# Mixture-of-experts stage: silu and gate product written back into PSUM, high part made by ScalarE, loads and preparation jobs placed anew

### What does this kernel compute?

```python
def _L0_ffn_ref(x, router_w, router_b, w1, b1, w2, b2, sw1, sb1, sw2, sb2):
    xf = x.reshape(-1, d_)
    probs = jax.nn.softmax(xf @ router_w + router_b, axis=-1)
    tw, ti = jax.lax.top_k(probs, K)
    tw = tw / jnp.sum(tw, axis=-1, keepdims=True)

    def body(acc, p):
        W1, B1, W2, B2, e = p
        h = jax.nn.silu(xf @ W1 + B1) @ W2 + B2
        cw = jnp.sum(jnp.where(ti == e, tw, 0.0), axis=-1)
        return (acc + cw[:, None] * h, None)
    routed, _ = jax.lax.scan(body, jnp.zeros_like(xf), (w1, b1, w2, b2, jnp.arange(w1.shape[0])))

    def shared_mlp(W1, B1, W2, B2):
        return jax.nn.silu(xf @ W1 + B1) @ W2 + B2
    shared = jnp.sum(jax.vmap(shared_mlp)(sw1, sb1, sw2, sb2), axis=0)
    return (routed + shared).reshape(b_, s_, d_)
```

### What was edited?

- The gate product and the silu of the block are written back to the hidden block's own PSUM banks; `sil` and `gf` are gone, and `yT` has a buffer of its own.
- ScalarE makes the high part `gh` from PSUM, behind the weight block that it makes three ahead; VectorE makes only the gate product and the low part, both with a PSUM operand.
- `hidden(u)` may write its banks once `g_split` of block u-2 is done, where it waited for that block's silu before.
- SyncE asks for the next group of weights three blocks earlier in its own order.
- The turning of the routing weights is one block later, the X jobs begin two blocks later, and the sums of F two blocks earlier than before; the last F piece is finished inside the loop.

```diff
--- before.py
+++ after.py
@@ -941,12 +941,11 @@
         wh, wl = sb("wh", [P, NW, WBLK], F32R), sb("wl", [P, NW, WBLK], F32R)
         zeros = sb("zeros", [P, CH], F32R)
         xh, xl = sb("xh", [P, KT, NT], F32R), sb("xl", [P, KT, NT], F32R)
-        sil, gf = sb("sil", [P, 2, NT]), sb("gf", [P, 2, NT])
+        yT = sb("yT", [P, KT, NT])
         gh, gl = sb("gh", [P, 2, NT], F32R), sb("gl", [P, 2, NT], F32R)
         gate = sb("gate", [P, NG, NT])
 
         z = gate[:, :, :].rearrange("p g c -> p (g c)")[:, 0:ALL * DIM].rearrange("p (t d) -> p t d", d=DIM)
-        yT = sil
         rwh, rwl = sb("rwh", [P, KT, EXPERTS], F32R), sb("rwl", [P, KT, EXPERTS], F32R)
         b2 = sb("b2", [EXPERTS, DIM])
         sb2 = sb("sb2", [P, KT])
@@ -976,11 +975,12 @@
 
         R = SHARED_BLOCKS
         XPARTS = 10
-        XJOB0 = R + 6
+        TURN_W = 5
+        XJOB0 = R + 8
         XSPREAD = XJOB0 + 6
-        FSUM = XSPREAD + 2
+        FSUM = XJOB0 + 4
         FSCALE = FSUM + F.SUMS
-        FROUND = FSCALE + 1
+        FROUND = FSCALE + 2
 
         def raw_of(u):
             i = u % WGRP
@@ -992,6 +992,9 @@
             b = 2 * (u % 2)
             flat = ps[:, :, :].rearrange("p b c -> p (b c)")[:, b * CH:b * CH + 2 * (CH + 1)]
             return flat.rearrange("p (h c) -> p h c", h=2)[:, :, 0:MID]
+
+        def halves(t):
+            return t.rearrange("p (h c) -> p h c", h=2)
 
         def out_bank(d, half):
             return ps[:, OUT, d * HALF:(d + 1) * HALF] if half == 0 else ps[:, OUT + 1 + d, 0:NT - HALF]
@@ -1017,9 +1020,11 @@
                     sp.dma_start(gate[i * EH:(i + 1) * EH, s, :], cw_rows[2 * q + i, :].partition_broadcast(EH)).then_inc(gate_in[s], 16)
 
             for u in range(BLOCKS):
-                g = u // WGRP + NRAW - 1
-                if u % WGRP == 0 and u and g < BLOCKS // WGRP:
-                    sp.wait_ge(w_split, u)
+
+                v = u + AHEAD
+                g = v // WGRP + NRAW - 1
+                if v % WGRP == 0 and g < BLOCKS // WGRP:
+                    sp.wait_ge(w_split, v)
                     load_moe_weights(sp, A, raws[g % NRAW][:, :], g, raw_in[g % NRAW])
                 if u == R - 3:
                     sp.wait_ge(cwf_kept, 2)
@@ -1074,18 +1079,17 @@
                 high(u)
             for u in range(BLOCKS):
                 act.wait_ge(hid_done, u + 1)
-                src = hid(u)
-                if u < R:
-                    if u >= 2:
-                        act.wait_ge(g_split, u - 1)
-                    dst, bias = gf, S.col("sb1")[:, u:u + 1]
-                else:
-                    if u >= R + 2:
-                        act.wait_ge(gate_done, u - R - 1)
-                    dst, bias = sil, S.col("b1")[:, u - R:u - R + 1]
-                act.activation(dst[:, u % 2, :].rearrange("p (h c) -> p h c", h=2), src, ACT.Silu, bias=bias).then_inc(silu_done, 1)
+                bias = S.col("sb1")[:, u:u + 1] if u < R else S.col("b1")[:, u - R:u - R + 1]
+                act.activation(hid(u), hid(u), ACT.Silu, bias=bias).then_inc(silu_done, 1)
                 if u + AHEAD < BLOCKS:
                     high(u + AHEAD)
+                if u < R:
+                    act.wait_ge(silu_done, u + 1)
+                else:
+                    act.wait_ge(gate_done, u - R + 1)
+                if u >= 2:
+                    act.wait_ge(out_done, u - 1)
+                act.activation(halves(gh[:, u % 2, :]), hid(u), ACT.Copy).then_inc(high_done, 1)
                 if XJOB0 <= u < XJOB0 + len(X.jobs):
                     X.act_job(act, u - XJOB0, ps[:, ROUTE, :])
                 if 2 <= u < 2 + XPARTS:
@@ -1103,13 +1107,12 @@
                 if u == 1:
                     act.wait_ge(shifted, 1)
                     act.activation(pr[:, :, :], lg[:, :, :], ACT.Exp).then_inc(exped, 1)
-                if u == 4:
+                if u == TURN_W:
                     act.wait_ge(cw_turned, 1)
                     act.activation(cwf[:, 0:OWN], ps[0:EXPERTS, ROUTE, :], ACT.Copy).then_inc(cwf_kept, 1)
-                if u == 5:
+                if u == TURN_W + 1:
                     act.wait_ge(cw_turned, 2)
                     act.activation(cwf[:, OWN:NT], ps[0:EXPERTS, ROUTE, 0:2], ACT.Copy).then_inc(cwf_kept, 1)
-            F.act_finish(act, F.PIECES - 1)
             act.wait_ge(out_done, BLOCKS)
             act.wait_ge(sb2_made, 1)
             for d in range(KT):
@@ -1157,19 +1160,13 @@
                     dve.tensor_tensor(rep[:, :, :], pr[:, :, :], over(s5[:, :]), ALU.mult).then_inc(cw_ready, 1)
 
             for u in range(BLOCKS):
-                dve.wait_ge(silu_done, u + 1)
                 if u >= R:
                     q = u - R
+                    dve.wait_ge(silu_done, u + 1)
                     dve.wait_ge(gate_in[q % NG], 32 * (q // NG + 1))
-                    if q >= 1:
-                        dve.wait_ge(g_split, u - 1)
-                    dve.tensor_tensor(gf[:, u % 2, :], sil[:, u % 2, :], gate[:, q % NG, :], ALU.mult).then_inc(gate_done, 1)
-                    dve.wait_ge(gate_done, q + 1)
-                if u >= 2:
-                    dve.wait_ge(out_done, u - 1)
-                dve.tensor_copy(gh[:, u % 2, :], gf[:, u % 2, :]).then_inc(high_done, 1)
+                    dve.tensor_tensor(hid(u), hid(u), halves(gate[:, q % NG, :]), ALU.mult).then_inc(gate_done, 1)
                 dve.wait_ge(high_done, u + 1)
-                dve.tensor_tensor(gl[:, u % 2, :], gf[:, u % 2, :], gh[:, u % 2, :].bitcast(F32), ALU.subtract).then_inc(g_split, 1)
+                dve.tensor_tensor(halves(gl[:, u % 2, :]), hid(u), halves(gh[:, u % 2, :]).bitcast(F32), ALU.subtract).then_inc(g_split, 1)
                 if u < 3:
                     route(u)
                 if XJOB0 <= u < XJOB0 + len(X.jobs):
@@ -1179,7 +1176,7 @@
                 at = u - FROUND - 1
                 if at >= 0 and at % 2 == 0 and at // 2 < F.PIECES:
                     F.dve_clamp(dve, at // 2)
-                if u == FSCALE:
+                if u == FSCALE + 1:
                     F.dve_scale(dve, ps[:, ROUTE, :])
             dve.wait_ge(out_done, BLOCKS)
             for d in range(KT):
@@ -1198,7 +1195,7 @@
             def hidden(u):
                 pe.wait_ge(w_split, u + 1)
                 if u >= 2:
-                    pe.wait_ge(silu_done, u - 1)
+                    pe.wait_ge(g_split, u - 1)
                 elif u == 0:
                     pe.wait_ge(x_lo, 3)
                 s = u % NW
```

### What does the profiler show before the change?

One profiled execution on the slowest core, in us unless ns is written; L12 is line 12 of the kernel. 1 busy time (PEld: TensorE's weight loads), 2 busy tenths in 40 slices (PEclk: granted clock), 3 DMA queues, 4 the chain that ended last, 5 costly groups with the idle time before them and its releaser, 6 DMA issues. The chain is left out here.

```text
span 569.1 us, 8919 instructions; the slowest of 8 cores (558.0 to 569.1 us)
## 1 busy us (share of the span) xinstructions
PE 468.2 (82%) x3325; PEld 436.2 (77%) x3325; DVE 394.3 (69%) x781; ACT 263.8 (46%) x523; POOL 148.8 (26%) x235
## 2 busy tenths in 40 slices
PE   0499799999999999999849699988879779973724
PEld 0398698999999999999738698988879657752712
DVE  2823577667676767676765779769979766756766
ACT  1422454555555555545326345243337447743642
POOL 0401111131113111011014668269825020000002
PEclk9998999999999999999977899989989968996756
DMA  7500032101000000000035065954453000000001
GB/s 180 193 1 0 1 123 74 29 2 47 0 29 2 29 2 9 1 10 2 2 93 209 3 168 145 310 134 143 138 148 87 1 0 1 2 1 1 0 1 37
DMA packets 13777, 33.51 MB, mean 59 GB/s; under 512 B 1805, under 2 KB 5863, under 8 KB 12071
## 3 DMA queue, kind: packets, MB, share of 16 engines
q1 hardware_dynamic: 12704, 30.93, 18.4%
q10 hardware_dynamic: 1031, 2.02, 1.2%
HBM read 32.28 MB, written 0.66 MB: 58 GB/s over the span
## 5 line engine op out<-in xcount | busy, mean ns | idle before, releaser
L405 POOL COPY x_p<-x_p 128x26 f32<-128x26 f32 x64 | 11.1, 206 | 185.0 <-ACT x_p L495 185.0
L591 DVE TENSOR_TENSOR x_ptl<-x_ps,x_pth 128x512 fp32r<-128x512 f32 (+1 forms) x96 | 50.1, 549 | 9.0 <-ACT x_pth L465 8.8
L465 ACT ACTIVATE x_pth<-x_ps 128x512 fp32r<-128x512 f32 (+1 forms) x96 | 47.0, 526 | 18.0 <-PE x_ps L742 17.5
L1228 PE MATMUL moe_ps<-moe_gh,moe_wh 128*128 128x256 f32 (+1 forms) x160 | 47.2, 295 | 6.0 <-DVE moe_gl L1172 5.9
L1212 PE MATMUL moe_ps<-moe_xh,moe_wh 128*128 128x258 f32 x160 | 48.0, 300 | 1.3 <-DVE moe_xl L1124 1.3
L742 PE MATMUL x_ps<-all_ident,x_p 128*128 128x128 f32 x320 | 45.9, 274 | 1.9 <-DVE all_wraw L661 1.1
L1212 PE MATMUL moe_ps<-moe_xl,moe_wh 128*128 128x258 f32 x160 | 47.1, 294 | 0.0
L1212 PE MATMUL moe_ps<-moe_xh,moe_wl 128*128 128x258 f32 x160 | 46.8, 293 | 0.0
L1228 PE MATMUL moe_ps<-moe_gh,moe_wl 128*128 128x256 f32 (+1 forms) x160 | 46.5, 290 | 0.0
L1228 PE MATMUL moe_ps<-moe_gl,moe_wh 128*128 128x256 f32 (+1 forms) x160 | 46.4, 290 | 0.0
L646 DVE TENSOR_SCALAR_CACHE_REDUCE x_p<-x_ps 128x1182 f32<-128x1182 f32 x32 | 44.3, 1383 | 3.0 <-PE x_ps L754 1.8
(11 more groups left out here) (391 smaller groups left out, 1462.5 us busy)
## 6 DMA issues: line engine op xcount, KB each, us to landing
moe_gate<-moe_cw_rows SPq DMA_DIRECT2D x64, 128.5 KB, 4.3
all_wraw<-in_wmoe SPq DMA_DIRECT2D x5, 1024.0 KB, 6.7
moe_raw<-in_wmoe SPq DMA_DIRECT2D x5, 1024.0 KB, 7.6
x_early<-in_wf SPq DMA_DIRECT2D x1, 2048.0 KB, 10.6
x_raw_kq<-in_wkq SPq DMA_DIRECT2D x7, 256.0 KB, 3.4
x_early<-in_xc SPq DMA_DIRECT2D x1, 1562.0 KB, 10.4
x_raw_v<-in_wv SPq DMA_DIRECT2D x4, 256.0 KB, 5.9
x_p<-in_wkT SPq DMA_DIRECT2D x1, 1024.0 KB, 15.6
```

The lines of the kernel that those rows point to most:

```text
L465: act.activation(turn_dst(pth, x, lo, hi), turn_src(x, g), ACT.Copy).then_inc(hi_done, 1)
L591: last = dve.tensor_tensor(turn_dst(ptl, x, lo, mid), turn_src(x, g)[:, 0:mid - lo, :], turn_dst(pth, x, lo, mid).bitcast(F32), ALU.subtract)
L1228: last = pe.matmul(out_bank(d, half), w[:, s, cut], x[:, u % 2, out_cols(half)], start=False, stop=(u == BLOCKS - 1 and i == 2 and (half = ...
```

### What were the times without the change?

| what | value |
|---|---|
| time, median of 3 | 571.22 us |
| span of the profiled execution, slowest core (core 1) | 569.1 us |
| the same execution's spans, all cores | 558.0 to 569.1 us |
| PE busy, share of the span | 468.2 us, 82% |
| DVE busy | 394.3 us, 69% |
| ACT busy | 263.8 us, 46% |
| POOL busy | 148.8 us, 26% |
| mean granted TensorE clock, core 1 | 0.927 |
| first and last silu of the stage | start at 302.6 and 445.5 us |
| ScalarE's copy for the high part of a 128x512 attention tile | 526 ns mean |

### What happened to the run time?

Change in run time: -3.2%.

The changed kernel takes 553.62 us (median of 4 runs, 552.93 to 554.79) beside 570.98 us for the kernel before on the same chip: 17.4 us less, a ratio of 0.9683 with a 95% interval of 0.965 to 0.9717.

A forecast was written before the change was run, and what follows sets the result against it. The prediction took TensorE, kept idle by VectorE and late weights, as the mixture stage's bound. Idle time (9 us), steadier clock (4) and tail (under 1), less 1 given back, made minus 13 us: 558 us, range 548 to 567.

The forecast's parts named there:

- The limit: Mixture stage: TensorE, longest queue, idles 14 of 140 us for VectorE and late weights, most in 400 to 420 us.
- The way out: Mixture blocks: VectorE keeps two operations with a PSUM operand, about 1.15 us a block, and stops being a limit.
- The durations: Mixture blocks: 549 ns for a VectorE subtraction with a PSUM operand, about 0.53 us for ScalarE's copy.
- The chain that frees the banks: Hidden banks: silu, product, copy, subtraction take 2.7 us while TensorE has some 4.3 us of work; the wait rarely binds.
- The weights: Mixture stage: ScalarE's 9.7 us wait for weights mostly goes with the earlier request, bringing part of 9 us idle time.
- The sum: Whole kernel: some 9 us of idle time, some 4 by steadier clock, under 1 in tail, about 1 back; net minus 13.
- The routing blocks: Routing blocks: the bank now waits behind VectorE's routing work, which costs back about 1 us.
- The way to the other side: Mixture blocks: VectorE's and ScalarE's queues wait for each other, 0.2 us a block over 40 blocks, about 579 us; slower 0.07.

### Why the prediction held, and where its steps missed

The main cause of the 17.4 us: in the kernel before, VectorE's three operations of a block had all their operands in SBUF and were stretched by GpSimd's work beside them, from 1.80 us (0.68, 0.43, 0.69) to 4.23 us in the block shown in their timeline (1.19, 1.40, 1.64), 2.80 us in the mean, where TensorE needs about 2.8. Written back into PSUM they take 0.70 us each, also beside GpSimd. With this part of the change alone the kernel took 553.9 us beside 571.6; with the old SBUF operands, but GpSimd's weight operation cut from 512 to 32 columns (the rest of the low part left out, TensorE's matmuls the same), it took 554.3 us.

- The limit: VectorE keeps TensorE waiting, most in 400 to 420 us. Right: TensorE's 15.5 busy us of those 20 became 20.0.
- The way out: VectorE is left with two operations in place of three. This step failed in its reason. With the high part moved to ScalarE and the data left in SBUF the kernel took 568.7 us, 3 us less than before; with the data in PSUM and the high part back on VectorE it took 553.5 and 554.3 us. Product, copy and low part depend on each other, so the copy stays in the round whoever makes it; what counted was that the operations left the SBUF operands. The prediction named these, beside a busy GpSimd, but used them only for the length of an operation and took the third operation's leaving for a part of the way out.
- The durations: 549 ns for an operation with a PSUM operand, and 526 for ScalarE's copy, were too short; 692 to 701 and 601 came. The rows they were read from are means over two forms, which the "+1 forms" in them says. Kept apart, the 128x512 form of VectorE's takes 682 ns:

```profile
L591 DVE TENSOR_TENSOR x_ptl<-x_ps,x_pth 128x512 fp32r<-128x512 f32 x64 | 41.0, 682 | 5.3 <-ACT x_pth L465 5.2
...
L591 DVE TENSOR_TENSOR x_ptl<-x_ps,x_pth 128x128 fp32r<-128x128 f32 x32 | 9.1, 284 | 3.7 <-ACT x_pth L465 3.6
```

  It did no harm, for 1.4 us a block is also well under TensorE's pace of 2.8.
- The chain that frees the banks (silu, product, copy, subtraction), estimated at 2.7 us: right as a total, though the durations used for its terms add up to 2.3. In core 0 after, one such chain ran from 338.23 to 340.97 us.
- The weights: the earlier request takes ScalarE's wait away and brings a part of the 9 us of idle time. The wait went, but its share can't be added to the others. Alone on the kernel before the request brought 4 us (567.7 beside 571.9); with the operands in PSUM alone and the request late, the whole gain was there although ScalarE waited 10.3 us for one of the two weight buffers. Inside the full change it is worth 7 us (560.2 us without it). There ScalarE's high part stands behind the weight block, and one wait of TensorE, 2.7 us, came from that; another, 2.4 us, came from gate rows that landed late. So in part it repairs a dependence that the change itself makes.
- The sum: minus 13 us, of it 9 of idle time, 4 by a steadier clock, under 1 in the tail, and 1 given back; measured minus 17.4. In the mean of the eight cores the stage went from 140.7 to 124.8 us. TensorE's idle time in it fell from 14.7 to 3.4 us, so 11 us in place of 9: this is the term that was too small. The same matmuls took 121.4 in place of 126.0 us, nearly 5 us, as the granted clock rose from 0.96 to 0.99. The tail brought nothing: after the last silu 122.7 us pass before and after.
- The routing blocks: 1 us given back for banks that now wait for VectorE. TensorE does wait there, 0.5 and 2.2 us in core 0, but nothing was lost: from the first silu of the eight shared blocks to that of the first expert block 31.0 us passed before (core 1) and 27.8 after (core 0), and a wait of 3.1 us for the routing weights is gone.
- The way to the other side, queues of VectorE and ScalarE that wait for each other, is real: it is a part of the 7 us that the late request costs in the full change, and the early request takes it away. The slowdown to 579 us did not come.

Not settled: whether the new places of the preparation jobs bring anything. With PSUM alone and the old places the ratio to before is 0.9709 (0.9657 to 0.9762), with all of the change 0.9683 (0.965 to 0.9717); a difference of a few tenths of a per cent would be hidden in that.

### What carries over to other kernels?

Look at the spread of one operation's durations, not at its mean: a 128x514 copy that takes 0.43 us at one time and 1.40 at another may be held up by a neighbour, and the timeline of the two engines side by side shows which. An intermediate that VectorE works on several times may be better left in PSUM, even where a PSUM copy alone is slower, if GpSimd works in SBUF beside it. Moving one link of a dependent chain to an idle engine shortens busy time and not the chain, and whatever stands ahead of that link in its new queue becomes part of the chain.

### What did the runs show of the hardware?

- In PSUM the 128x514 cast takes 693 ns, in SBUF undisturbed 415 to 430. Over a block it is 2.09 us against 1.80, so that VectorE would have more to do by this change where GpSimd is idle; no run here shows such a kernel. The Trainium skill, "VectorE: DVE Perf Modes", section "Why PSUM operands drop a tier", says that VectorE has only one read port on PSUM, so that the mode in which one source is read through both SBUF ports is not to be had there; the two durations agree.
- Single-source reductions over SBUF did not feel GpSimd: a 128x512 reduction took 0.67 to 0.68 us beside it and without it (at 403.93 and 411.56 us in core 1 before; GpSimd worked from 403.42 to 405.08 us and stood idle from 411.09 us). The Trainium skill, "SBUF — State Buffer", section "Who interferes with whom", says for trn2 that this operation never contends; the rows agree.
- The interference goes both ways: GpSimd's weight operation took 1443 and 1568 ns in the mean for its two buffers beside VectorE's SBUF operations (300 to 430 us) and takes 1288 and 1294 ns beside the PSUM ones (300 to 429 us).
- TensorE's clock fell after idle stretches. In core 1 before, 310 to 320 us has TensorE busy 6.75 of 10 us, and the next 10 us are granted 0.83; 410 to 420 us has it busy 5.56, and the next 10 us are granted 0.83, with 74 matmuls where a full slice has 86. A mean of 0.83 is a mix of the two levels, 1.2 and 2.4 GHz: in slices of 1 us TensorE is idle from 417 to 419 us, granted 0.50 or 0.51 from 421 to 424 us with 6 or 7 matmuls a us, and 1.00 from 424 us on with 10 or 11. So idle time was paid for twice:

```profile
410.00:420.00 10.00, 5.56 (x44) 5.27 (x44) 9.83 (x12) 2.53 (x4) 3.64 (x3) 1.00 0.61 166
420.00:430.00 10.00, 10.00 (x74) 10.00 (x73) 6.69 (x13) 5.19 (x8) 2.93 (x3) 0.83 0.66 185
```
